# Second retention layer: projections by halves, one output product, root links between sums and masks

**Profile.** One profiled execution on the slowest core, in us unless ns is written; L12 is line 12 of the kernel. 1 busy time (PEld: TensorE's weight loads), 2 busy tenths in 40 slices (PEclk: granted clock), 3 DMA queues, 4 the chain that ended last, 5 costly groups with the idle time before them and its releaser, 6 DMA issues. The chain is left out here.

```text
span 1349.5 us, 33737 instructions
## 1 busy us (share of the span) xinstructions
PE 1130.6 (84%) x10118; PEld 1028.3 (76%) x10119; DVE 918.6 (68%) x2697; ACT 721.6 (53%) x1763; POOL 736.7 (55%) x928
## 2 busy tenths in 40 slices
PE   7999999993189999468999999853999999999900
PEld 6899999983189999446777766643999999999900
DVE  4788888873567777247888888634666666666447
ACT  2344444442267777245666666433666666666525
POOL 0257777775447777611466667663344444444467
PEclk9999999996599999779999999955999999999955
DMA  9111112000333333142221120113111111111156
GB/s 261 40 59 58 43 43 75 29 32 28 98 97 105 105 102 102 62 129 79 95 85 47 57 92 31 33 38 88 51 54 55 55 55 55 54 53 55 33 193 193
DMA packets 81530, 101.72 MB, mean 75 GB/s; under 512 B 15154, under 2 KB 59698, under 8 KB 81010
## 3 DMA queue, kind: packets, MB, share of 16 engines
q1 hardware_dynamic: 55730, 60.96, 15.7%
q0 software_dynamic: 17280, 35.69, 8.0%
q10 hardware_dynamic: 8448, 4.20, 1.1%
HBM read 60.93 MB, written 44.11 MB: 78 GB/s over the span
## 5 line engine op out<-in xcount | busy, mean ns | idle before, releaser
L1062 POOL DMA_INDIRECT expert_out<-e_ysb,e_idx x284 | 291.8, 1027 | 280.4 <-ACT e_ysb L1101 182.7
L1223 PE MATMUL banks<-e_x_hi,e_w_hi 128*128 128x256 f32 x852 | 254.1, 298 | 0.1
L1223 PE MATMUL banks<-e_x_hi,e_w_lo 128*128 128x256 f32 x852 | 242.3, 284 | 0.0
L1223 PE MATMUL banks<-e_x_lo,e_w_hi 128*128 128x256 f32 x852 | 242.1, 284 | 0.0
L1235 PE MATMUL banks<-w_dn,e_h 128*128 x1704 | 213.4, 276 | 0.0
L1194 DVE TENSOR_TENSOR e_h<-banks,e_sgl 128x512 f32<-128x512 f32 x213 | 147.1, 691 | 96.2 <-PE banks L1223 95.1
L1235 PEld LDWEIGHTS banks<-w_dn,e_h 128*128 128x128 f32 x1704 | 203.2, 193 | 0.0
L1088 ACT ACTIVATE e_sgl<-banks 128x512 f32<-128x512 f32 x213 | 127.3, 598 | 113.3 <-PE banks L1223 103.2
L1223 PEld LDWEIGHTS banks<-e_x_hi,e_w_hi 128*128 128x128 f32 x852 | 164.2, 193 | 0.3 <-issue 0.3
L1223 PEld LDWEIGHTS banks<-e_x_lo,e_w_hi 128*128 128x128 f32 x852 | 164.4, 193 | 0.0
L1223 PEld LDWEIGHTS banks<-e_x_hi,e_w_lo 128*128 128x128 f32 x852 | 164.1, 193 | 0.0
(11 more groups left out here) (275 smaller groups left out, 2490.7 us busy)
## 6 DMA issues: line engine op xcount, KB each, us to landing
e_xg<-scattered SPq DMA_DIRECT2D x142, 130.0 KB, 2.1
b_cy<-expert_out SPq DMA_DIRECT2D x32, 256.0 KB, 3.1
f_y<-expert_out SPq DMA_DIRECT2D x32, 256.0 KB, 3.3
expert_out<-e_ysb,e_idx POOLq DMA_INDIRECT x284, 2.2
a_xb<-in_x SPq DMA_DIRECT2D x16, 256.0 KB, 2.9
out<-f_x ACTq DMA_DIRECT2D x16, 256.0 KB, 3.0
scattered<-in_spare SPq DMA_DIRECT2D x2, 1040.0 KB, 6.4
scattered<-in_spare SPq DMA_DIRECT2D x16, 130.0 KB, 2.6
```

The lines of the kernel that those rows point to most:

```text
L1062: nc.gpsimd.indirect_dma_start(out=expert_out, out_offset=bass.IndirectOffsetOnAxis(ap=idx[d.slot][:, i:i + 1], axis=0), in_=ysb[d.slot][: ...
L1223: mm = nc.tensor.matmul(banks[bank_of(j, c)][:, i * ROWS:(i + 1) * ROWS], w_[c.slot][:, g, f:f + P], x_[c.slot][:], start=(k == 0), stop=( ...
```

**Starting point.**

| what | value |
|---|---|
| time, median of 3 | 1353.11 us (1352.28 to 1361.79) |
| profiled execution, time | 1351.29 us |
| profiled execution, span | 1349.5 us |
| granted TensorE clock, mean of the span | 0.916 |
| TensorE busy | 1130.6 us (84%) |
| VectorE busy | 918.6 us (68%) |
| ScalarE busy | 721.6 us (53%) |
| GpSimd busy | 736.7 us (55%) |

**Task.**

```python
xh = x.reshape(B, S, 8, 16)
q, k, v = (einsum('bshd,hde->bshe', xh, W) for W in (Wq, Wk, Wv))
scores = einsum('bnhd,bmhd->bhnm', q, k) * D[None]          # D: causal decay of each head
ret = einsum('bhnm,bmhd->bnhd', scores, v)
ret = (ret - mean(ret)) * rsqrt(var(ret) + EPS)             # for each head
ret = ret.reshape(B, S, 128) * gn_w + gn_b
gated = x @ W1
x = layernorm(x + (gated * sigmoid(gated) + ret) @ W2)
```

**Change tried.** The weights of q, k and gate, and the transposed input of each sequence, are split into a high and a low f32r half; each of the three projections is three f32r products of 512 columns in place of one in f32. ScalarE writes the high half of the input by a second copy, and GpSimd the low half by a subtraction. The scale, bias and gate of the output are applied by two VectorE operations (`og`, `oT`) in place of one, and four f32 products remain of the ten output products. The gate projection comes after the first half of the scores. In full steps VectorE alternates the links of the inverse root with the eight operations of the weighted sum and the two masks of the second half.

```diff
-    def link(self, ins):
+    def made(self, ins):
         self.k += 1
         ins.then_inc(self.sem, 1)
+
+    def ready(self):
         self.eng.wait_ge(self.sem, self.t.n * self.per + self.k)
+
+    def link(self, ins):
+        self.made(ins)
+        self.ready()
 
...
+            def begin(self, dve, v, t):
                 self.chain.start(dve, t)
...
+            def estimate(self):
+                self.chain.made(nc.vector.tensor_scalar(self.y[:].bitcast(I32), self.bits[:], -1.0, float(0x5F3759DF),
+                                                        ALU.mult, ALU.add))
+
+            def square(self):
+                self.chain.made(nc.vector.tensor_tensor(self.sq[:], self.y[:], self.y[:], ALU.mult))
+
+            def halved(self):
+                self.chain.made(nc.vector.tensor_tensor(self.sq[:], self.sq[:], self.half[:], ALU.mult))
+
+            def better(self):
+                self.chain.made(nc.vector.scalar_tensor_tensor(self.y[:], self.sq[:], 1.5, self.y[:], ALU.add, ALU.mult))
+
...
+            def first_part(self, c, t):
+                y, w, r = self.y[self.slot(t)], self.wt[self.slot(t)], self.r[self.slot(t)]
+                return nc.vector.scalar_tensor_tensor(
+                    r[:, c, :], y[:, c, :], w[:, c:c + 1],
+                    xres[:, bass.ds(t.n * CH + c, 1), :].rearrange("p o d -> p (o d)"), ALU.mult, ALU.add)
+
+            def second_part(self, c, t):
+                y, w, r = self.y[self.slot(t)], self.wt[self.slot(t)], self.r[self.slot(t)]
+                return nc.vector.scalar_tensor_tensor(r[:, c, :], y[:, CH + c, :], w[:, CH + c:CH + c + 1],
+                                                      r[:, c, :], ALU.mult, ALU.add)
...
-                w_2, w_2g = sb("w2", [P, P]), sb("w2g", [P, P])
-                gb_hi, gb_lo = sb("gb_hi", [1, D], F32R), sb("gb_lo", [1, D], F32R)
-                ones_r = sb("ones_r", [1, P], F32R)
+                w_2 = sb("w2", [P, P])
+                hi_q, hi_k, hi_1 = sb("hi_q", [P, P], F32R), sb("hi_k", [P, P], F32R), sb("hi_1", [P, P], F32R)
+                lo_q, lo_k, lo_1 = sb("lo_q", [P, P], F32R), sb("lo_k", [P, P], F32R), sb("lo_1", [P, P], F32R)
                 xb = [sb(f"xb{i}", [P, CH, D]) for i in range(2)]
                 xT = [sb(f"xT{i}", [P, T]) for i in range(2)]
+                x_hi = [sb(f"x_hi{i}", [P, T], F32R) for i in range(2)]
+                x_lo = [sb(f"x_lo{i}", [P, T], F32R) for i in range(2)]
                 qr = [sb(f"qr{i}", [P, T]) for i in range(2)]
...
+                        if a:
+                            pool.wait_ge(xT_ev, a.n + 1)
+                            nc.gpsimd.tensor_tensor(x_lo[a.odd][:], xT[a.odd][:], x_hi[a.odd][:].bitcast(F32), ALU.subtract
+                                                    ).then_inc(x_lo_there, 1)
...
+                    act.wait_ge(s_early, n_w)
+                    for hi, w in ((hi_q, w_q), (hi_k, w_k), (hi_1, w_1)):
+                        nc.scalar.copy(hi[:], w[:]).then_inc(hi_there, 1)
                     act.wait_ge(wv_mm, 1)
                     nc.scalar.copy(w_v[:], B[0][:, 0:P]).then_inc(wv_there, 1)
                     act.wait_ge(w2_mm, 1)
                     nc.scalar.copy(w_2[:], B[1][:, 0:P]).then_inc(w2_there, 1)
-                    nc.scalar.activation(w_2g[:], B[1][:, 0:P], ACT.Copy, scale=g_w[:, 0:1]).then_inc(w2_there, 1)
-                    act.wait_ge(gb_mm, 1)
-                    nc.scalar.copy(gb_hi[:], B[2][0:1, 0:D]).then_inc(gb_hi_there, 1)
...
+                            nc.scalar.copy(x_hi[a.odd][:], T0[:, :])
                             nc.scalar.copy(xT[a.odd][:], T0[:, :]).then_inc(xT_ev, 1)
...
-                            wait_count(act, y_mm, b.n - 1)
+                            wait_count(act, oT_there, b.n - 1)
                             nc.scalar.activation(sgT[b.odd][:], T1[:, :], ACT.Silu).then_inc(sg_there, 1)
...
+                    def root_beside(c1, b, y):
+                        comb.wait_loaded(dve, y)
+                        root.begin(dve, var, c1)
+                        comb.first_part(0, y)
+                        root.chain.ready()
+                        root.estimate()
+                        comb.first_part(1, y)
+                        root.chain.ready()
+                        root.square()
+                        comb.first_part(2, y)
+                        root.chain.ready()
+                        root.halved()
+                        comb.chain.start(dve, y)
+                        comb.chain.made(comb.first_part(3, y))
+                        root.chain.ready()
+                        root.better()
+                        dve.wait_ge(sc_mm, 2 * b.n + 2)
+                        masked(1, 0)
+                        root.chain.ready()
+                        root.square()
+                        masked(1, 1)
+                        root.chain.ready()
+                        root.halved()
+                        comb.chain.ready()
+                        comb.chain.end()
+                        comb.second_part(0, y)
+                        root.chain.ready()
+                        root.better()
+                        comb.second_part(1, y)
+                        root.chain.ready()
+                        root.square()
+                        comb.second_part(2, y)
+                        root.chain.ready()
+                        root.halved()
+                        comb.second_part(3, y).then_inc(comb.used, 1)
+                        root.chain.ready()
+                        root.better()
+                        root.chain.ready()
+                        root.chain.end()
+                        dve.wait_ge(comb.used, y.n + 1)
...
-                            root.compute(dve, var, c1)
-                        if b:
-                            masked_scores(b, 1)
                         if y:
-
                             wait_count(dve, x2_there, y.n - 1)
-                            comb.sum(dve, y)
+                        if c1 and b and y:
+                            root_beside(c1, b, y)
+                        else:
+                            if c1:
+                                root.compute(dve, var, c1)
+                            if b:
+                                masked_scores(b, 1)
+                            if y:
+                                comb.sum(dve, y)
                         if c2 and b:
                             residual(c2)
...
+                            nc.vector.scalar_tensor_tensor(og[:], T1[:, :], g_w[:, 0:1], oc[:], ALU.mult, ALU.mult
+                                                           ).then_inc(t_made, 1)
+                        if d:
+                            router.choose(dve, LG, d)
+                        if d:
+                            router.rows_of(dve, RK, d)
+                        if c1:
+                            dve.wait_ge(t_made, c1.n + 1)
+                            dve.wait_ge(sg_there, c1.n + 1)
 
                             wait_count(dve, y_mm, c1.n)
-                            nc.vector.tensor_tensor(oT[:], T1[:, :], oc[:], ALU.mult).then_inc(oT_there, 1)
-                        if d:
-                            router.choose(dve, LG, d)
-                        if d:
-                            router.rows_of(dve, RK, d)
+                            nc.vector.scalar_tensor_tensor(oT[:], og[:], g_b[:, 0:1], sgT[c1.odd][:], ALU.add, ALU.add
+                                                           ).then_inc(oT_there, 1)
...
+                    def by_halves(to, hi, lo, t):
+                        nc.tensor.matmul(to[:], hi[:], x_hi[t.odd][:], start=True, stop=False)
+                        nc.tensor.matmul(to[:], hi[:], x_lo[t.odd][:], start=False, stop=False)
+                        return nc.tensor.matmul(to[:], lo[:], x_hi[t.odd][:], start=False, stop=True)
...
                     def project_out(c2):
                         pe.wait_ge(oT_there, c2.n + 1)
-                        pe.wait_ge(sg_there, c2.n + 1)
-                        nc.tensor.matmul(T0[:].rearrange("p (c d) -> p c d", c=CH), ones_r[:],
-                                         gb_hi[:].unsqueeze(1).to_broadcast([1, CH, D]), start=True, stop=False,
-                                         skip_group_check=True)
-                        nc.tensor.matmul(T0[:].rearrange("p (c d) -> p c d", c=CH), ones_r[:],
-                                         gb_lo[:].unsqueeze(1).to_broadcast([1, CH, D]), start=False, stop=False,
-                                         skip_group_check=True)
                         for i in range(CH):
-                            nc.tensor.matmul(T0[:, i * D:(i + 1) * D], sgT[c2.odd][:, i * P:(i + 1) * P], w_2[:],
-                                             start=False, stop=False, skip_group_check=True)
-                            mm = nc.tensor.matmul(T0[:, i * D:(i + 1) * D], oT[:, i * P:(i + 1) * P], w_2g[:],
```

(94 more changed lines are left out.)

**Effect.** Run time stayed within half a per cent, up by 0.25%.

| | before | changed |
|---|---|---|
| median, 42 executions each | 1353.92 us | 1358.2 us |
| lowest to highest | 1349.31 to 1362.88 | 1350.35 to 1363.79 |
| changed to before | | 1.0025, 95% interval 1.0013 to 1.0038 |
| profiled execution: time, span | 1351.29, 1349.5 us | 1357.29, 1355.5 us |
| granted clock, mean of the span | 0.916 | 0.897 |

The account below looks back on a forecast made before the run. It read TensorE as nearly full but an equally long loop through ScalarE, VectorE, GpSimd and scatters as binding full steps. Full steps +2, filling -4, draining -5, together -7 us: 1346 us, range 1332 to 1357.

Parts of the forecast that it names:

- The steps while the pipeline fills: Four or five filling steps without scatters, at minus 1 us each: -4 us in the sum.
- TensorE's relief: Full steps: output products give 1.7 us, three projections by halves 0.6 more; TensorE alone would allow steps of about 16 us.
- another loop of the same length: Full steps: b_r_x, b_var, VectorE's root, masks and sums, b_cn_sq, GpSimd's powers, last scatters, next b_r_x; no output product or projection.
- Some ten full steps at plus 0 to 0.3 us: Full steps, bound by the second loop, become slightly longer: +2 us in the sum.
- the far case: Root's late end and GpSimd's subtraction lengthen ten steps by 1 us, TensorE loses clock: 1364 us; slower by over 1%, 0.12.
- GpSimd's subtraction: Full steps: GpSimd gets a subtraction, no time given; beside a busy VectorE it counts only in the strongest opposite case.
- The interleaving: Full steps, second loop: interleaving saves some 0.35 us of gaps between root links (0.19 us long, 0.22 apart).
- The 0.61 us of `b_yb`: Full steps: root ends last, so b_yb moves behind it and ahead of b_cn_sq; with gaps saved, 0.25 us longer.
- Two or three draining steps at minus 2 us: Draining steps, clock at half and output product on the path, gain 2 us each: -5 us in the sum.

**Why the prediction was wrong.**

The forecast was 1346 us, 7 us faster; the kernel became 0.25% slower by the ratio (1358.2 against 1353.92 us in the medians). The main cause: the new projections and output product bring two costs that take back what the interleaving gives. TensorE, relieved of work, waits and loses its clock, and GpSimd's subtraction can stretch an operation of the root on VectorE. With the interleaving alone the kernel took 1349.11 us, ratio 0.9964; the whole change is at 1.0025. In the changed kernel's trace the clock is the larger cost of the two: five of the ten full steps had a granted clock of 0.76 to 0.82 and took 8.2 us more together than five of the 18.1 us that undisturbed steps at full clock took, while one step with a stretched link took 0.9 us more.

Experiments bear this out. With GpSimd's subtraction left out and TensorE's wait filled in the loop, the changed kernel came to 1350.15 us, ratio 0.9965, level with the interleaving alone. Left out alone, the subtraction gave back 0.43 points (1353.12 us, ratio 0.9982); the filled wait alone gave 0.36 (1354.99 us, ratio 0.9989, an interval that overlaps that of the changed kernel). So by the times the subtraction gave back no less than the clock, and how the 0.6 points divide between the two is not settled: in the traces either edit also moved the places where the clock fell and where the subtraction stood beside a link.

The sum can be held against the trace of the changed kernel, by the starts of `b_r_x`, ScalarE's normalised rows, which begin each step. The steps while the pipeline fills were to give 4 us and gave 2.3; the ten full steps were to cost 2 and cost 6.0; the draining steps were to give 5 and cost 2.0.

- That TensorE's relief would bring nothing in full steps because another loop of the same length bound them came out so. (It was put at 2.3 us a step; of this the output products gave 1.5 in place of 1.7, 2.65 to 1.14 us at full clock.) With the subtraction out and the wait filled, the relieved kernel ran its filled steps in 18.0 to 18.2 us; with TensorE's full work kept and only the interleaving put in, most took 17.9 to 18.0.
- "Some ten full steps at plus 0 to 0.3 us" is the step that failed in the full part: they took 0.6 us more each, 19.1 against 18.5. The loss of the clock was named, but as the far case, without a term in the sum. The trace before held the sign: `b_r_x` was what TensorE's next work waited for, so the freed time was likely to gather in front of it. After that wait of 2 us stand transposes and products of 8 columns, and the clock fell to half for the scores, logits and output products (scores 2.09 us where 1.15 were). The loop of the forecast ran through VectorE's sums and `b_cn_sq`, the squares from which GpSimd forms the power, and had no logits on it. But GpSimd's scatters wait for the logits and its power stands behind the scatters: before, it waited another 0.56 us for `b_cn_sq`; in a half-clock step it began straight behind the last scatter and 1.14 us later after `b_r_x`, and that step was 1.16 us longer. With the wait filled, six steps in a row at full clock took 18.0 to 18.1 us.
- GpSimd's subtraction was named without a price. It takes 1.27 us a step, and when a link of the root falls beside it, that link takes 1.29 us in place of 0.19. With the root put back in a row this happened in each step, and the kernel took 1374.18 us; in the trace of the changed kernel it happened in one full step, of 19.0 us.
- The interleaving was undersized, by four: VectorE's stretch from `b_var`, the head variances, to its end was to shrink by 0.35 us and shrank by 1.4 (from 7.46 us, 769.77 to 777.23 before, to 6.06 us at full clock with both costs out, and 6.07 with the interleaving alone). Not only the gaps between links go, the links also overlap with the 0.35 us sums beside them: they follow each other every 0.36 us as a pair. The 0.61 us of `b_yb`, ScalarE's copy of the root, then had no weight behind it, since GpSimd's scatters ended later (772.37) than `b_cn_sq` (771.76).
- "Two or three draining steps at minus 2 us" failed by more than the full steps did, 7 us. Nothing was gained there, and two losses can be read. The first draining step took 18.1 us at a clock of 0.81, where 16.8 were at full clock. That goes with the clock and not with the subtraction: with the subtraction left out the step took 16.4 us at full clock, and with the loop filled besides, 18.1 at 0.81. In the last draining step the four output products are shorter, 2.04 us where ten took 4.9 at half clock, but start 2.9 us later after `b_r_x`:

```profile
895.19 2.04 PE L1713 MATMUL banks<-b_w,b_oT 128*128 128x128 f32 x8 [1.94 <-DVE b_oT L1652]
```

They wait 1.94 us for `b_oT`, which now stands behind the routing in VectorE's order, and the addition behind them begins 4.65 us after `b_r_x`, before 4.66. That order was not changed by itself in any run.

**What to carry to other kernels.**

Before TensorE is relieved, ask what it will wait for then, and whether what stands behind that wait is on the loop: here the freed time gathered in one wait, and the work behind it ran at half clock. Follow every chain that ends on the same operation, not only the longest: here the second one, logits and scatters, was 0.56 us shorter and became the loop. A step that the forecast relieves may gain nothing if the relieved work is also put behind something else. An operation moved to GpSimd was not free where VectorE ran small operations on two SBUF operands beside it; beside one that reads PSUM it cost VectorE nothing. Time a change of several parts one part at a time: here the part worth keeping, 0.36% faster, was hidden under the others.

**What the runs showed of the hardware.**

- A VectorE operation of 0.19 us (128 x 32, two operands in SBUF) took up to 1.30 us while GpSimd's subtraction of 128 x 512 (1.27 us, two SBUF operands) ran. The masks (128 x 1024, one operand in PSUM, one in SBUF) kept their 1.22 us beside it. The Trainium skill, page "GPSIMD Engine Reference", section "8. Key points", says that GpSimd shares its SBUF interfaces with VectorE and that they contend for VectorE instructions with two SBUF inputs; the traces agree, and show the short instruction held for about as long as GpSimd's lasts.
- It was not TensorE's busy time as such that went with the clock. With the root in a row TensorE was busy 174.07 us of 216 and had 0.97 of its clock (its longest waits, of 2 us for the masks, stood between products of 128 and 512 columns); in the changed kernel it was busy 194.26 us of 216 at 0.90, with its wait of 2 us ahead of transposes and products of 8 columns. Which of the differences between the two counts was not tried.
- Small dependent operations on VectorE, each 0.18 to 0.19 us long and 0.22 us apart in a row, cost far less beside independent ones: a link and a 0.35 us sum together took 0.36 us.
